# VectorE's steps reordered around independent instructions, and the first norm's statistics made ahead of the second norm's

### Which function is being tuned?

```python
x = x + tanh(g_xattn[0]) * xattn(layernorm(x), ctx, ctx, mask, Wq, Wk, Wv, Wo)
x = x + tanh(g_ffn[0]) * ffn(layernorm(x), Wr, W1, b1, W2, b2)

def xattn(query, key, value, mask, Wq, Wk, Wv, Wo):      # x: 4x1024x256, ctx: 4x77x256, 16 heads of 16
    Q, K, V = proj(query, Wq), proj(key, Wk), proj(value, Wv)
    scores = where(mask == 0, -inf, Q @ K.T / sqrt(16)); scores = where(causal, -inf, scores)
    return (softmax(scores) @ V) @ Wo

def ffn(x, Wr, W1, b1, W2, b2):                          # 48 experts, 4 slices each
    logits = xf @ Wr.T                                   # 4096 x 48
    vals, idx = top_k(logits.T, 128)                     # each expert takes 128 tokens
    w = softmax(vals)
    h = gelu(einsum('ecd,esdm->ecsm', xf[idx], W1) + b1)
    y = (einsum('ecsm,esmk->ecsk', h, W2) + b2) * w
    return zeros.at[idx].add(y)                          # scattered back to the tokens
```

### What was edited?

Six things. The loads of the first batch of x are split, so that the four tiles which the first statistics read are fetched ahead of Wq and Wo. In the preparation VectorE copies the kept context ahead of weighting the values, and TensorE gets two short groups of two matmuls whose result is not used. The first norm's statistics of groups 2 to 7 are made in pairs in steps 2, 3 and 4, right behind the maxima, where before one group stood at the end of each of steps 0 to 6. In the picking, the first `max` of a step stands ahead of the maxima, and the `max_index` of one round stands between other rounds' `max` and `match_replace`. The copy of each list into `work` is gone: the first round reads the logits themselves. In the last rounds two folds stand together.

```diff
 WARM = 18
-EARLY_WARM, STEP_WARM = 10, 12
+EARLY_WARM, CTX_WARM, STEP_WARM = 10, 2, 12
 JUMP = 6
+STATS_AT = {0: (1,), 2: (2, 3), 3: (4, 5), 4: (6, 7)}
 FIRST = 6
...
         def _(sp):
-            def load_x(b, u):
-                sp.dma_start(xpairs[:, 4 * b:4 * b + 4, u, :],
-                             x[b, u * HALF:(u + 1) * HALF, :].rearrange("(j p) d -> p j d", p=P)
-                             ).then_inc(x_in[2 * b + u], 16)
+            def load_x(b, u, j=0, n=4):
+                at = u * HALF + j * P
+                sp.dma_start(xpairs[:, 4 * b + j:4 * b + j + n, u, :],
+                             x[b, at:at + n * P, :].rearrange("(j p) d -> p j d", p=P)).then_inc(x_in[2 * b + u + (2 * B if n < 4 and not j else 0)], 16)
             def load_w1(e, *slices):
...
             load_proj(wk, Wk, "wk_in")
-            load_x(0, 0)
-            load_x(0, 1)
+            load_x(0, 0, 0, 2)
+            load_x(0, 1, 0, 2)
             load_proj(wq, Wq, "wts_in")
             load_proj(wo, Wo, "wts_in")
+            load_x(0, 0, 2, 2)
+            load_x(0, 1, 2, 2)
             for i in range(2, 2 * B):
...
                     normalise(k, k % 2, ln1, k, xn, "xn_ready")
-                if k + 1 < NT // SETS:
-                    first_rstd(k + 1)
+                for g in STATS_AT.get(k, ()):
+                    first_rstd(g)
                 if past(k, PICK + 1):
...
             def statistics(g):
-                if g % 2 == 0:
-                    for i in range(2):
-                        dve.wait_ge(x_in[g + i], 16)
+                for i in range(2):
+                    dve.wait_ge(x_in[g // 2 * 2 + i + (0 if g else 2 * B)], 16)
                 for i in range(SETS):
...
             statistics(0)
+            dve.wait_ge(s["p_prep"], 3)
+            for c in range(KC):
+                link(dve.tensor_copy(kept_ctxT[:, c, :], score_ps[:, c, 0:B * NK]), True)
+            assert prep[0] == V_KEPT_CTX
             link(dve.tensor_copy(vaug[:, :, :, DK:DV], keep_col[:].rearrange("p (b h a) -> p b h a", h=1, a=1)
                                  .broadcast_to([NK, B, H, 1])), True)
-            dve.wait_ge(s["p_prep"], 2)
             for b in range(B):
...
             assert prep[0] == V_VALUES
-            dve.wait_ge(s["p_prep"], 3)
-            for c in range(KC):
-                link(dve.tensor_copy(kept_ctxT[:, c, :], score_ps[:, c, 0:B * NK]), True)
-            assert prep[0] == V_KEPT_CTX
             dve.wait_ge(s["p_prep"], 4)
...
                 dve.wait_ge(s["a_prep"], A_GATE)
-            def load_logits(g):
-
-                dve.wait_ge(s["lg_sb"], LT * g + LT)
-                dve.wait_ge(s["places"], ROUNDS * g)
-                dve.tensor_copy(work[:, 0:1, :], logit_by_group[:, g % GB:g % GB + 1, :]).then_inc(s["loaded"], 1)
-
-
+            def row(q, r):
+
+                g = q // LT
+                return work[:, r % 3, :] if r else logit_by_group[:, g % GB, :]
             def most_of(q, at, rr):
...
                 if r == 0:
-                    dve.wait_ge(s["loaded"], apart(dve, s, q // LT + 3))
+                    dve.wait_ge(s["lg_sb"], apart(dve, s, LT * (q // LT) + LT))
                 else:
...
                     dve.wait_ge(s["filed"], apart(dve, s, 2 * q + 2))
-                dve.max(m8[:, v, rr, :], work[:, r % 3, :]).then_inc(s["eight"], 1)
+                dve.max(m8[:, v, rr, :], row(q, r)).then_inc(s["eight"], 1)
             def take_out(q, at, rr):
...
                     return
-                if r > 1:
+                if RS * q + rr > 1:
                     dve.wait_ge(s["places"], apart(dve, s, RS * q + rr - 1))
                 dve.wait_ge(s["eight"], apart(dve, s, RS * q + rr + 1))
-                dve.match_replace(work[:, (r + 1) % 3, :], m8[:, v, rr, :], work[:, r % 3, :], TAKEN
+                dve.match_replace(work[:, (r + 1) % 3, :], m8[:, v, rr, :], row(q, r), TAKEN
                                   ).then_inc(s["taken"], 1)
             def places_of(q, at, rr):
...
                 dve.wait_ge(s["eight"], apart(dve, s, RS * q + rr + 1))
-                dve.max_index(i8[:, v, rr, :], m8[:, v, rr, :], work[:, r % 3, :]).then_inc(s["places"], 1)
+                dve.max_index(i8[:, v, rr, :], m8[:, v, rr, :], row(q, r)).then_inc(s["places"], 1)
             def tops(t):
...
             def step(k):
...
                 picking, folding = k >= PICK, folded[0] < CHAIN and k > PICK + 2 * LT
+                if picking:
+                    most_of(q, at, 0)
                 if there(k, SLAG):
                     tops(k - SLAG)
+                if k >= SLAG:
+                    for g in STATS_AT.get(k, ()):
+                        statistics(g)
                 if picking:
-                    if at == 0:
-                        load_logits(q // LT)
-                    most_of(q, at, 0)
                     take_out(q, at, 0)
+                    if q:
+                        places_of(q - 1, (q - 1) % LT, RS - 1)
+                    most_of(q, at, 1)
                     places_of(q, at, 0)
-                    most_of(q, at, 1)
                     take_out(q, at, 1)
...
                     take_out(q, at, 2)
-                    places_of(q, at, 2)
                 if there(k, OLAG):
...
                     take_out(q, at, 3)
+                    places_of(q, at, 2)
                 if there(k, OLAG):
                     second_aggr(k - OLAG)
-                if picking:
-                    places_of(q, at, 3)
                 if folding:
...
             def last_step(k):
...
                 most_of(q, at, 0)
+                if there(k, DLAG):
+                    first_sum(k - OLAG)
                 take_out(q, at, 0)
+                if there(k, DLAG):
+                    places_of(q - 1, (q - 1) % LT, RS - 1)
                 places_of(q, at, 0)
-                if there(k, OLAG):
+                most_of(q, at, 1)
+                if there(k, DLAG):
+                    second_stats(k - OLAG)
+                elif there(k, OLAG):
                     first_sum(k - OLAG)
-                most_of(q, at, 1)
-                if there(k, OLAG):
+                take_out(q, at, 1)
+                if there(k, DLAG):
+                    second_aggr(k - OLAG)
+                places_of(q, at, 1)
+                most_of(q, at, 2)
+                if there(k, OLAG) and not there(k, DLAG):
                     second_stats(k - OLAG)
-                take_out(q, at, 1)
-                places_of(q, at, 1)
-                if there(k, OLAG):
+                take_out(q, at, 2)
+                places_of(q, at, 2)
+                if there(k, OLAG) and not there(k, DLAG):
                     second_aggr(k - OLAG)
-                most_of(q, at, 2)
+                most_of(q, at, 3)
                 if there(k, DLAG):
                     weighted(k - DLAG)
-                take_out(q, at, 2)
-                places_of(q, at, 2)
-                most_of(q, at, 3)
                 take_out(q, at, 3)
...
                     prepare_rest()
-                if k + 1 < NT // SETS:
-                    statistics(k + 1)
+                if k < SLAG:
+                    for g in STATS_AT.get(k, ()):
+                        statistics(g)
             for k in range(NT + SLAG, NT + GLAG):
                 last_step(k)
-            load_logits(NG - 1)
             for at in range(LT):
...
                     most_of(q, at, rr)
-                    fold()
+                    fold(1 if RS * at + rr == SORT + 1 else 2)
                     take_out(q, at, rr)
                     places_of(q, at, rr)
-                    fold()
             assert folded[0] == FOLDS
...
                     if t >= 8:
-                        act.wait_ge(s["loaded"], t // LT + 1)
+                        act.wait_ge(s["places"], ROUNDS * (t // LT - 2) + 1)
+                        act.wait_ge(s["taken"], (ROUNDS - 1) * (t // LT - 2) + 2)
                     j = t // 2 % 4
...
         def _(pe):
-            def warm(n):
+            def warm(n, to=bank[3][:, 0:P]):
                 for _ in range(n):
-                    pe.matmul(bank[3][:, 0:P], ident[:], ident[:], start=True, stop=True)
+                    pe.matmul(to, ident[:], ident[:], start=True, stop=True)
             pe.wait_ge(s["consts"], C_IDENT)
...
             mm.then_inc(s["p_prep"], 1)
+            warm(CTX_WARM)
             pe.wait_ge(s["v_prep"], V_CTX)
...
             mm.then_inc(s["p_prep"], 1)
+            warm(CTX_WARM, score_ps[:, 3, 0:P])
             pe.wait_ge(s["v_prep"], V_KEPT_CTX)
...
             vheads = vaug.rearrange("p b (c h) d -> p c b h d", c=KC)
+            pe.wait_ge(s["v_prep"], V_VALUES)
             for i in CHUNKS:
...```
```

More of the change, by code:

```diff
@@ L87 @@
 V_KEPT = V_CTX + 9
-V_VALUES = V_KEPT + 1 + B
-V_KEPT_CTX = V_VALUES + KC
-V_KEYS = V_KEPT_CTX + 1 + HR
+V_KEPT_CTX = V_KEPT + KC
+V_VALUES = V_KEPT_CTX + 1 + B
+V_KEYS = V_VALUES + 1 + HR
 V_BLOCKS = V_KEYS + NCH
```

(6 more changed lines are left out.)

### Where does the old version spend its time?

How to read it: one execution, slowest core, us unless ns; L and a number is a source line. 1 busy time by engine, 2 the same in 40 slices (tenths; PEclk the granted TensorE clock), 3 DMA queues, 4 the chain that set the end, 5 groups by cost and what they waited for, 6 DMA issues and landing times. The chain is left out here.

```text
span 645.7 us, 13869 instructions
## 1 busy us (share of the span) xinstructions
PE 552.4 (86%) x4858; PEld 492.1 (76%) x4858; DVE 355.1 (55%) x1243; ACT 298.4 (46%) x745; POOL 356.8 (55%) x431
## 2 busy tenths in 40 slices
PE   7799899999999999995103999999999998999980
PEld 5587788888888888874002899999999887999980
DVE  4645459999999999998997122222222221222220
ACT  0264566777677767763002244444344333444430
POOL 3373655666666666642211776756566655666431
PEclk8887899999999999999555999999999999999996
DMA  8992000200020002000932389899888897999922
GB/s 237 359 362 72 18 17 18 83 17 21 18 87 18 21 18 86 17 21 18 308 101 49 100 227 259 246 242 247 247 232 232 214 263 192 242 238 259 238 31 24
DMA packets 80938, 91.97 MB, mean 142 GB/s; under 512 B 8901, under 2 KB 54374, under 8 KB 80870
## 3 DMA queue, kind: packets, MB, share of 16 engines
q1 hardware_dynamic: 68479, 77.27, 37.2%
q0 software_dynamic: 10944, 12.64, 11.7%
q10 hardware_dynamic: 1447, 1.18, 0.8%
HBM read 75.21 MB, written 15.86 MB: 141 GB/s over the span
## 5 line engine op out<-in xcount | busy, mean ns | idle before, releaser
L1052 ACT ACTIVATE probT<-score_ps,b1T 128x128 f32<-128x128 f32 x384 | 109.5, 368 | 166.7 <-PE score_ps L1301 166.7
L1301 PE MATMUL score_ps<-xT,w 128*128 128x128 f32 x1024 | 131.5, 282 | 0.5 <-DVE xT L921 0.5
L1301 PEld LDWEIGHTS score_ps<-xT,w 128*128 128x128 f32 x1024 | 125.9, 197 | 1.2 <-DVE xT L921 0.7
L522 POOL DMA_INDIRECT out_dram<-x,meta x48 | 77.6, 1617 | 78.6 <-DVE x L940 72.7
L940 DVE TENSOR_SCALAR x<-bank,meta 128x256 f32<-128x256 f32 x48 | 23.2, 484 | 173.0 <-DMA out_dram<-x,meta 161.7
L444 POOL TENSOR_TENSOR prob<-top,prob 128x1232 f32<-128x1232 f32 x32 | 72.0, 2249 | 21.8 <-DVE top L682 21.8
L1184 PE MATMUL score_ps<-proj,probT 124*128 124x34 f32 (+2 forms) x640 | 77.8, 271 | 0.1
L1184 PEld LDWEIGHTS score_ps<-proj,probT 124*128 124x128 f32 (+1 forms) x640 | 77.3, 194 | 0.3 <-ACT probT L984 0.3
L417 POOL TENSOR_SCALAR ln_var<-ln_mv 128x1 f32<-128x1 f32 (+1 forms) x40 | 9.2, 230 | 97.3 <-DVE ln_mv L713 65.5
L501 POOL DMA_INDIRECT meta<-table,slot_of x48 | 47.0, 979 | 14.6 <-issue 14.0
L674 DVE FIND_INDEX8 i<-m,work 112x8 uint32<-112x256 f32 x128 | 53.5, 418 | 0.0
(11 more groups left out here) (188 smaller groups left out, 938.0 us busy)
## 6 DMA issues: line engine op xcount, KB each, us to landing
w<-in_L_ffn_W_dram SPq DMA_DIRECT2D x160, 256.0 KB, 4.4
xall<-in_L_ffn_W_dram SPq DMA_DIRECT2D x60, 256.0 KB, 4.0
proj<-in_L_ffn_W_dram SPq DMA_DIRECT2D x20, 256.0 KB
xall<-in_x_dram SPq DMA_DIRECT2D x8, 512.0 KB, 10.1
normed<-x SPq DMA_DIRECT2D x32, 128.0 KB, 1.7
out_dram<-xall SPq DMA_DIRECT2D x8, 512.0 KB, 3.6
table<-prob ACTq DMA_DIRECT2D x2, 384.0 KB, 4.8
meta<-table,slot_of POOLq DMA_INDIRECT x48, 4.0
```

The lines of the kernel that those rows point to most:

```text
L522: pool.indirect_dma_start(out_rows, bass.IndirectOffsetOnAxis(ap=meta[:, e, 0:1].bitcast(U32), axis=0), yo[:, e % 2, :], None, compute_op= ...
L1052: act.activation(hT[:, e % 2, m, :], h_psum[e % 2][:, m, :], ACT.Gelu, bias=b1T[:].rearrange("p n c -> p (n c)")[:, NM * e + m:NM * e + m + 1]
L1301: mm = pe.matmul(h_psum[e % 2][:, m, :], w1[e % W][:, sl, k, c::2], xgT[:, e % 2, k, :], start=(k == 0), stop=(k == KC - 1))
```

### What were the times without the change?

| what | value |
|---|---|
| time, median of 3 runs | 648.57 us (648.39 to 650.5) |
| the profiled execution's own time, and its span | 647.38 us, 645.7 us |
| mean granted TensorE clock | 0.929 |
| busy in 130 to 210 us | PE 76.64, DVE 76.58, ACT 56.76, POOL 50.62 of 80.00 us |
| busy in 210 to 290 us | PE 74.90, DVE 76.81, ACT 55.38, POOL 48.38 of 80.00 us |
| busy in 48 to 130 us | PE 77.41, DVE 54.43, ACT 51.62, POOL 47.40 of 82.00 us |
| starts of the subtraction of the maxima (once a step), steps 2 to 9 | 31.99, 38.58, 45.46, 55.29, 67.16, 77.46, 86.51, 94.18 us |
| the same, steps 11 to 13 | 110.22, 117.90, 125.54 us |
| the same, steps 26 to 28 | 229.91, 238.12, 246.20 us |
| the last one (step 33) | 286.56 us |
| `load_logits` of the last list | 312.06 us |

### What was predicted before the run?

Up to about 334 us, VectorE was taken to nearly fill the loop from step 9, with GpSimd and VectorE waiting for each other before; gains of 3 + 7 + 10 + 1.5 = 21.5 us gave 627 us, range 619 to 636 us.

### What happened to the run time?

Run time went down by 3.0%.

The changed kernel takes 628.93 us (median of 4 runs, 627.08 to 632.61) against 648.48 us before (647.3 to 650.5), a ratio of 0.9702 with a 95% interval of 0.9652 to 0.9752: 19.6 us faster.

A forecast was written before the change was run, and what follows sets the result against it.

The forecast's parts named there:

- Early steps: Steps 5 to 8: GpSimd's subtraction waits for first_rstd and the end of VectorE's step; 7 us counted as gain.
- The forecast's price for making the statistics in pairs: Steps 2 to 4: pairs of statistics standing ahead of the weighting give back some 1 to 2 us each.
- The 10 us of excess over 7.67 us: Steps 5 to 8 together were said to exceed 7.67 us each by about 10 us.
- Preparation: Before the loop: split load ends VectorE's wait for x perhaps 1.5 us sooner, 1.65 us of weighting leave the path; 3 us.
- Picking steps with folds: Sixteen steps of 8.2 us where VectorE has no slack: 0.5 us a step comes back, 8 us.
- Picking steps without folds: Eight steps of 7.67 us: TensorE's own order of work lets only 0.3 us each be counted, 2 us.
- From step 33 to the merge: Last steps and the last list's copy: 1.5 us counted as gain.
- The expert stage: Behind the loop, from about 334 us: should move along rigidly with the earlier start.
- The rival that was named: Steps 2 to 4: pairs hold TensorE back 3.4 us each, lower clock, picking TensorE-bound; 652 us; slower by over 0.3%: 0.02.

### Why was the prediction right?

Predicted were 627 us (619 to 636) for a kernel that took 648.5 us; 628.9 us were measured. The gain has three causes, all ahead of the expert stage, 20.76 us in all. VectorE's picking lost its copy and the waits between a `max` and the instruction that needs its result: 8.78 us. The first norm's statistics no longer hold up the second norm's on GpSimd, so that from step 5 on TensorE neither stands idle for long nor falls to its lower clock: 6.84 us. The preparation became shorter: 5.15 us. With the old picking put back alone the kernel took 638.4 us, with the old schedule of the statistics 636.3 us and with the old preparation 634.8 us; the experts' slots, with which the expert stage begins, were ready 8.74, 7.41 and 4.47 us later than in the changed kernel. The prediction had 3 + 7 + 11.5 = 21.5 us. The sum came out with terms that erred both ways, 3.9 us too small in two of them and 4.4 us too large in two others; that it was off by only 2 us in the time was in part luck.

**Early steps (forecast 7 us, measured 6.84 us): right in size and about the order on GpSimd, incomplete about the path.** The forecast said that GpSimd's subtraction waits behind the first norm's deviations, and these for the end of VectorE's step. With nothing but this order on GpSimd changed in the old kernel, it took 640.4 us where it took 647.4 us, and steps 5 to 8 shrank from 38.89 to 30.87 us. The forecast had the wrong piece as the one held up: it was not the subtraction but the second norm's deviation of the next tile, taken up 3.0 us after its statistics were ready. Through ScalarE that left TensorE idle for 1.39 us, and then at half the clock (0.50 in 58 to 62 us), and the step took 11.87 us. Over steps 4 to 7, which took 10.4 us more than steps 5 to 8 do after, TensorE worked 7.2 us longer on the same number of matmuls and stood idle 3.2 us longer; the forecast named neither for these steps. The new schedule was also not the best cure: from step 2 to step 9 the old kernel with only GpSimd's order changed took 53.51 us, the changed kernel 55.35 us.

The Trainium skill, in "TensorE: Matmul & The Clock Gate", section "Part 1: The HAM clock gate", says that the clock follows how busy the array has lately been; the trace agrees, with 0.78 granted over the long steps and 1.00 once the order was changed. In "PSUM — Partial Sum Buffer", section "Engine vs sequencer instructions", it says that the queue of GpSimd is strictly first in, first out; the trace agrees, as the second norm's ready deviation was left standing for 3.0 us.

The forecast's price for making the statistics in pairs, 1 to 2 us in each of steps 2 to 4, was 1.35 and 1.20 us in steps 2 and 3 (6.59 and 6.88 us became 7.94 and 8.08 us), while step 4 became shorter (9.83 to 8.67 us). Two slips stood in the count. The 10 us of excess over 7.67 us belong to steps 4 to 7 (2.2, 4.2, 2.6 and 1.4 us); steps 5 to 8 exceed it by 8.2 us. And 1 to 2 us given back in each of three steps leave 4 to 7 us of the 10, of which the forecast took the upper end.

**Preparation (forecast 3 us, measured 5.15 us): too small.** The split load let the statistics begin 2.26 us sooner where 1.5 us were forecast, and the 1.65 us of weighting left the path, less 0.45 us of waiting and overlap: the key matmuls started 3.46 us sooner. This is worked out from the two timelines; no run parts the load from the order. The rest, 1.69 us, is a term that the prediction lacked: the key matmuls themselves took 2.34 us instead of 4.03 us, at a granted clock of 1.00 (15 to 18 us) instead of 0.62 (18 to 22.5 us). The two groups of extra matmuls are not the reason, since without them step 2 started at 26.83 us just the same.

**Picking steps with folds (forecast 0.5 us a step, 8 us; measured 0.33 us a step, 5.22 us): the saving on VectorE was right, its worth too large.** Before, the `match_replace` right behind its `max`, two in each of these steps, started 0.51 to 0.56 us after it; after, no `match_replace` stands right behind its `max`, and the copy is gone. But the claim that VectorE alone sets these steps failed: before, TensorE's score matmuls had waited for VectorE 13 times there, 5.2 us in all; once VectorE was faster, it waited 6 times for TensorE's output projection, 2.1 us in all. After the change these sixteen steps take 124.92 us, with VectorE busy for 121.47 us and TensorE for 121.66 us, so neither has much slack.

**Picking steps without folds (forecast 0.3 us a step, which is 2.4 us and was counted as 2 us; measured 0.35 us in all): the step that failed.** The prediction saw that TensorE's own order might bind there and still counted 0.3 us. The changed kernel shows the pace without picking: steps 5 to 8 take 7.66 us each at full clock with TensorE busy for 30.13 of 30.66 us, ScalarE for 22.32, GpSimd for 18.16 and VectorE for 13.36 us. Steps 10 to 12 took 7.67, 7.68 and 7.64 us before. They were already at that pace, and what VectorE saved came back as waiting: in each of the eight steps it now waits for the output projection, 3.3 us in all, a wait that the trace of before does not show there. The same pace bounds the steps with folds: they took 8.13 us each before, so at most some 0.47 us a step could come back, less than the 0.5 us that were counted; this is an estimate from these two numbers.

**From step 33 to the merge (forecast 1.5 us, measured 3.21 us): too small.** The forecast gave no sum for its 1.5 us. 2.27 us lie between the subtraction of step 33 and the last list's first operation, and 0.94 us behind it, of which the copy was 0.40 us.

**The expert stage (forecast: moves rigidly).** The measured medians agree: 19.6 us faster where the slots came 20.8 us sooner. In the profiled execution the stage was 5.86 us longer than before, with these waits of VectorE for the scatter into the output (before, then after):

```profile
DVE x L940 <- DMA out_dram<-x,meta: 158.2, 40, 5.8
```

```profile
DVE x L947 <- DMA out_dram<-x,meta: 174.3, 42, 5.8
```

With the same expert program, profiles of the five variants show 294.4 to 296.7 us for it. Whole runs of one kernel differ by about as much (627.1 to 632.6 us after, 646.6 to 651.5 us before), so most of the 5.86 us can be what executions of one kernel differ by; no run shows it. Whether some 1 to 2 us of it belong to the change stays open.

The rival that was named, slower at 652 us because the paired statistics would drop TensorE to the lower clock in steps 2 to 4, came true in part only. In 39 to 47 us after, the granted clock was 0.65, but in 42 to 49 us before it was lowered too, to 0.76, and from step 5 on it was 1.00. The price of the pairs was 1.35 and 1.20 us in steps 2 and 3 and nothing in step 4, where the rival had 3.4 us in each.

### What carries over to other kernels?

On an engine that works in program order, look at what stands behind an instruction that waits: here a piece of work that was not urgent held up one that was, two engines further on TensorE went idle, and its clock fell, so that 3.2 us of idle time in four steps came with 7.2 us of slower matmuls. Try the smallest move first: changing that one place in the order brought 8.7 us in the early steps, more than the new schedule. Where an engine is nearly full, put independent instructions between two that depend on each other, but count the gain only down to the pace of the next engine; steps that lack the work in question show that pace. A forecast made of several terms should be checked term by term against marks in the trace, as this one came close in its sum with four of its five terms off.

### What did the runs show of the hardware?

On VectorE an instruction that needed the result of the one before started 0.55 us after it where an independent one started 0.33 us after it, 0.22 us more, for `max` on 112x256 in float32. In the sixteen picking steps with folds, all 32 `match_replace` that stood right behind their `max` started 0.51 to 0.56 us after it. The Trainium skill, in "VectorE: DVE Perf Modes", section "The DRAIN you can't avoid", says that a semaphore after each of a chain of copies costs nothing extra. No run here makes the same pair with and without its semaphore, so this is neither borne out nor denied. What the traces show is another difference, between a neighbour that needs the eight values and one that does not. With the old order, the copy and the single folds put back together the slots came 8.74 us later; the share of the 0.22 us alone in this is not shown.

TensorE's clock in the preparation differed between executions of the same instructions. In 8 to 13 us it was 0.66 in the kernel before and 1.00 in the kernel before with GpSimd's order changed, whose program for TensorE and VectorE is the same; the sixteen matmuls of the values took 5.37 and 3.68 us. In 18 to 22.5 us, behind 3.10 and 4.77 us of idle time, both were at a low clock, 0.62 and 0.50. In the changed kernel, where TensorE stood idle for 0.47 us ahead of the key matmuls, these ran at 1.00; in the one run without the four extra matmuls it stood idle for 0.96 us, and they ran at 1.00 too.
